# Two gated cross-attention layers on one core: the expert stage in two halves of the tokens, placed between the layers

**Trace summary.** How to read it: one execution, slowest core, us unless ns; L and a number is a source line. 1 busy time by engine, 2 the same in 40 slices (tenths; PEclk the granted TensorE clock), 3 DMA queues, 4 the chain that set the end, 5 groups by cost and what they waited for, 6 DMA issues and landing times.

```text
span 1486.7 us, 25975 instructions
## 1 busy us (share of the span) xinstructions
PE 1362.8 (92%) x7558; PEld 1147.8 (77%) x7560; DVE 981.8 (66%) x2389; ACT 851.0 (57%) x2233; POOL 864.2 (58%) x1042
## 2 busy tenths in 40 slices
PE   5789999999999999999999975689999999999836
PEld 4678888888888888888888752478888888888712
DVE  5256556566565665665665659757777777877886
ACT  3356565665565665665655532267767767767600
POOL 5476475475575674764854526256766766766333
PEclk9899999999999999999999996799999999999965
DMA  3011010010010110100100002011111111111001
GB/s 115 15 36 36 1 51 22 0 56 14 21 36 13 35 28 7 49 21 0 61 24 1 1 4 80 9 50 51 51 42 49 49 43 49 49 43 35 1 1 56
DMA packets 27381, 48.68 MB, mean 33 GB/s; under 512 B 3841, under 2 KB 3969, under 8 KB 27330
## 3 DMA queue, kind: packets, MB, share of 16 engines
q1 hardware_dynamic: 27330, 48.06, 10.3%
HBM read 45.95 MB, written 2.10 MB: 32 GB/s over the span
## 4 chain that ended last, share of the span: by engine, by line
PE 78%; DVE 10%; ACT 3%; issue 3%; POOL 1%; DMA 1%; DVEq 0%; SPq 0%; ACTq 0%; POOLq 0%
PE q_bank L277 9%; PE q_bank L279 9%; PE q_bank L278 9%; PE d_bank L277 6%; PE d_bank L279 6%; PE d_bank L278 6%; PE o_bank L277 4%; PE o_bank L279 4%; PE o_bank L278 4%; PE s_bank L895 3%; PE t_bank L484 3%; PE s_bank L277 2%; PE s_bank L279 2%; PE s_bank L278 2%; PE t_bank L318 2%
## 5 line engine op out<-in xcount | busy, mean ns | idle before, releaser
L427 POOL TENSOR_TENSOR probs<-probs,rs 128x512 f32<-128x512 f32 x128 | 133.2, 1041 | 212.3 <-DVE rs L716 212.3
L616 ACT ACTIVATE probs<-s_bank,nb,rq 128x320 f32<-128x320 f32 x256 | 156.5, 619 | 157.0 <-DVE nb L707 157.0
L277 PE MATMUL q_bank<-xT_lo,wq_hi 128*128 128x512 f32 x480 | 196.0, 408 | 4.7 <-DVE vc_lo L787 4.3
L279 PE MATMUL q_bank<-xT_hi,wq_hi 128*128 128x512 f32 x480 | 190.6, 397 | 0.0
L278 PE MATMUL q_bank<-xT_hi,wq_lo 128*128 128x512 f32 x480 | 190.5, 397 | 0.0
L293 POOL TENSOR_TENSOR rq<-rq_var,mhalf 128x8 f32<-128x8 f32 x64 | 105.6, 1651 | 96.4 <-DVE rq_var L326 96.3
L301 POOL TENSOR_TENSOR sq<-sq 128x512 f32<-128x512 f32 x64 | 82.6, 1291 | 126.7 <-ACT sq L309 126.6
L741 DVE TENSOR_TENSOR qT_lo<-q_bank,qT_hi 128x512 fp32r<-128x512 f32 x60 | 41.5, 691 | 166.4 <-ACT sq L309 166.4
L309 ACT ACTIVATE sq<-q_bank 64x512 f32<-64x512 f32 x240 | 142.2, 592 | 8.8 <-PE t_bank L318 6.0
L703 DVE TENSOR_REDUCE nmx<-s_bank 128x1 f32<-128x320 f32 x256 | 112.8, 482 | 2.0
L277 PEld LDWEIGHTS q_bank<-xT_lo,wq_hi 128*128 128x128 f32 x480 | 90.7, 189 | 28.1 <-DVE vc_lo L787 6.1
(11 more groups left out here) (284 smaller groups left out, 4267.8 us busy)
## 6 DMA issues: line engine op xcount, KB each, us to landing
raw_a<-in_wq SPq DMA_DIRECT2D x64, 256.0 KB, 2.7
raw_a<-in_wkv SPq DMA_DIRECT2D x32, 256.0 KB, 2.8
raw_o<-in_wo SPq DMA_DIRECT2D x32, 256.0 KB, 2.8
raw_o<-in_wo SPq DMA_DIRECT2D x8, 512.0 KB, 3.5
raw_a<-in_wo SPq DMA_DIRECT2D x8, 512.0 KB, 3.6
xs<-in_x SPq DMA_DIRECT2D x8, 256.0 KB, 5.0
out<-xs SPq DMA_DIRECT2D x8, 256.0 KB, 2.0
rows_in<-in_fw SPq DMA_DIRECT2D x1, 1024.0 KB, 5.7
```

Source lines behind the costliest of these rows:

```text
L277: pe.matmul(dst, lhs[0], rhs[1], start=start, stop=False)
L279: return pe.matmul(dst, lhs[0], rhs[0], start=False, stop=stop)
L427: pool.tensor_tensor(p2[:, :, 0:256], p2[:, :, 0:256], r2.to_broadcast([P, 2, 256]), ALU.mult)\
L616: act.activation(probs[:, par, j, 0:320], s_bank[j % 2][:, 0:320], ACT.Exp, bias=nb[:, par, j:j + 1], scale=rq[:, head, tile:tile + 1], ac ...
```

**Timings so far.**

- median of 3 runs: 1490.43 us (1485.66 to 1491.4)
- profiled execution, own time: 1488.44 us
- its span in the profile: 1486.7 us
- PE busy: 1362.8 us, 92%
- PEld busy: 1147.8 us, 77%
- DVE busy: 981.8 us, 66%
- POOL busy: 864.2 us, 58%
- ACT busy: 851.0 us, 57%
- mean granted TensorE clock: 0.958 of full speed

**Task.**

```python
x = x + tanh(g_xattn[0]) * xattn0(layernorm(x), ctx, ...)   # keys: 64 context rows and the 256 tokens
x = x + tanh(g_ffn[0]) * experts(layernorm(x), router_weight, router_bias, expert_bias)
x = x + tanh(g_xattn[1]) * xattn1(layernorm(x), ctx, mask, ...)   # keys: the 64 context rows
x = x + tanh(g_ffn[1]) * ffn1(layernorm(x), weight, bias)

def experts(flat, router_weight, router_bias, expert_bias):
    scores = softmax(flat @ router_weight.T + router_bias)   # 64 experts
    topk_w, topk_idx = top_k(scores, 8)
    w_dense = zeros(T, 64) with topk_w at topk_idx
    return flat * topk_w.sum(-1) + w_dense @ expert_bias

def ffn1(x, weight, bias):   # both rounded to 4-bit floats with a power-of-two scale for each 32 values
    return quantize_mxfp4(x) @ quantize_mxfp4(weight).T + bias
```

**Change tried.** The stage is cut into two halves of four token tiles. The half of tiles 0 to 3 is normalised, transposed and routed in the last two slots of layer 0 and its draining slots; the rest of it and the second half stand in the filling slots of layer 1 (slots -1,2 to -1,7), and so does the layer norm ahead of layer 1, with its transposes in (-1,4) and (0,0). The router's product gives tokens by experts at once, so that the transposes of logits fall away. The own-expert sum of tiles 0 and 1 stays one DVE instruction each; for tiles 2 to 7 ACT scales the rows and POOL adds them to `xs`. The rows of `fw` are rounded one tile at a time in groups 0 and 7 of layer 1, with their own buffers. The last output unit of layer 0 goes to another PSUM bank (`output_bank`). The parts shown are of, in this order, layer 0's POOL, PE and DVE, layer 1's POOL, PE, ACT and DVE, the weight rounding, and the functions of the expert stage.

```diff
+                if isinstance(g, int) and g * SLOTS + s >= UNITS - 3:
+                    i = g * SLOTS + s - (UNITS - 3)
+                    if i == 0:
+                        pool.wait_ge(L.kv_mm, KEY_TILES * GROUPS)
+                        pool.wait_ge(L.q_mm, UNITS)
+                    piece1(pool, layers[1], 0, i)
...
+                if at(g, s, LAST, 6):
+                    norm_pool(pool, 1, [0])
...
+                if at(g, s, GROUPS, 0):
+                    moe_router(pe, 0)
+                    moe_router(pe, 1)
...
+                if at(g, s, LAST, 7):
+                    for i in range(HT):
+                        moe_columns(pe, i)
+                if at(g, s, GROUPS, 0):
+                    moe_router(pe, 2)
+                    moe_router(pe, 3)
...
+                last = at(g, s, LAST, 7)
+                if last:
+                    inverse_sum(1)
+                    moe_normalize(dve, 0)
+                if at(g, s, GROUPS, 1):
+                    moe_largest(dve, 0)
+                    moe_chosen(dve, 0)
...
+                if at(g, s, -1, 2):
+                    moe_own_add(pool, 0)
+                if at(g, s, -1, 4):
+                    norm_pool(pool, 2, [0])
+                if at(g, s, -1, 5):
+                    moe_own_add(pool, 1)
...
+                if at(g, s, -1, 7):
+                    norm_pool(pool, 2, [1])
+                for i in range(WT):
+                    for part in range(2):
+                        if at(g, s, *W_ROUND[i][part]):
+                            weight_scaling(pool, i, part)
...
+                if at(g, s, -1, 2):
+                    moe_kept(pe, 0)
+                if at(g, s, -1, 4):
+                    for i in range(HT):
+                        moe_mix(pe, i)
+                    for i in range(HT, TILES):
+                        moe_columns(pe, i)
+                    for i in range(HT, TILES):
+                        moe_router(pe, i)
+                    for i in range(HT):
+                        pre1_columns(pe, i)
+                    pe.wait_ge(tr_lo, NCT + TILES + HT)
+                if at(g, s, -1, 5):
+                    moe_kept(pe, 1)
+                if at(g, s, -1, 6):
+                    for i in range(HT, TILES):
+                        moe_mix(pe, i)
...
+                if at(g, s, 0, 0):
+                    for i in range(HT, TILES):
+                        pre1_columns(pe, i)
+                    pe.wait_ge(tr_lo, NCT + 2 * TILES)
+                for i in range(WT):
+                    if at(g, s, *W_COLUMNS[i]):
+                        weight_columns(pe, i)
...
+                if at(g, s, -1, 2):
+                    moe_own_scaled(act, 0)
+                    moe_kept_copy(act, 0)
+                if at(g, s, -1, 4):
+                    for i in range(HT, TILES):
+                        moe_column_copy(act, i)
+                    moe_exp(act, 1)
+                    for i in range(HT):
+                        pre1_high(act, i)
+                if at(g, s, -1, 5):
+                    moe_kept_copy(act, 1)
+                    moe_own_scaled(act, 1)
+                if at(g, s, 0, 0):
+                    for i in range(HT, TILES):
+                        pre1_high(act, i)
+                for i in range(WT):
+                    if at(g, s, *W_COLUMNS[i]):
+                        weight_copy(act, i)
...
+                if at(g, s, -1, 2):
+                    stats(dve, 1, [1])
+                    moe_own(dve, 0)
+                    moe_normalize(dve, 1)
+                if at(g, s, -1, 4):
+                    moe_mixed(dve, 0)
+                    stats(dve, 2, [0])
+                    moe_largest(dve, 1)
+                    pre1_columns_dve(dve, 0)
+                    moe_chosen(dve, 1)
+                if at(g, s, -1, 6):
+                    moe_mixed(dve, 1)
+                if at(g, s, -1, 7):
+                    stats(dve, 2, [1])
+                if at(g, s, 0, 0):
+                    pre1_columns_dve(dve, 1)
...
+                for i in range(WT):
+                    for part in range(2):
+                        if at(g, s, *W_ROUND[i][part]):
+                            weight_rounding(dve, i, part)
...
-            units(WT // 2)
+            units(0)
...
+        W_LOAD = [(-1, 6), (0, 3), (0, 7), (7, 2)]
+        W_ROUND = [((0, 1), (0, 2)), ((0, 4), (0, 5)), ((7, 0), (7, 1)), ((7, 3), (7, 4))]
+        W_COLUMNS = [(0, 4), (0, 7), (7, 3), (7, 6)]
+        w_bank = o_bank[1][:, 256:512].bitcast(BF16)
...
+        def weight_rounding(dve, i, part):
+            if part == 0:
+                largest, twice, inverse = [fwm[:, j, :] for j in range(3)]
+                dve.wait_ge(fw_in, (i + 1) * 16)
+                link(dve, dve.tensor_reduce(largest, row_blocks(fwv[:, :]), AX.X, ALU.max, apply_absolute_value=True))
+                link(dve, dve.tensor_scalar(largest, largest, LEAST, None, ALU.max))
+                dve.tensor_scalar(inverse.bitcast(U32), largest.bitcast(U32), EXP_MASK, EXP_MASK, ALU.bitwise_and,
+                                  ALU.bitwise_xor)
+                link(dve, dve.tensor_scalar(twice.bitcast(U32), largest.bitcast(U32), EXP_MASK, None,
+                                            ALU.bitwise_and))
+                dve.tensor_scalar(twice, twice, 0.5, None, ALU.mult).then_inc(w_unit, 1)
+            else:
+                dve.wait_ge(w_scaled, i + 1)
+                link(dve, dve.tensor_scalar(fwv[:, :], fwv[:, :], 3.0, -3.0, ALU.min, ALU.max))
+                link(dve, dve.tensor_scalar(fwa[:, :].bitcast(U32), fwv[:, :].bitcast(U32), EXP_MASK, None,
+                                            ALU.bitwise_and))
+                link(dve, dve.tensor_scalar(fwa[:, :], fwa[:, :], 0.5, ROUND, ALU.max, ALU.mult))
+                dve.tensor_tensor(fwv[:, :], fwv[:, :], fwa[:, :], ALU.add).then_inc(w_rounded, 1)
+
+        def weight_scaling(pool, i, part):
+            if part == 0:
+                pool.wait_ge(w_unit, i + 1)
+                pool.tensor_tensor(row_blocks(fwv[:, :]), row_blocks(fwv[:, :]), row_wide(2), ALU.mult)\
+                    .then_inc(w_scaled, 1)
+            else:
+                pool.wait_ge(w_rounded, i + 1)
+                pool.tensor_tensor(fwv[:, :], fwv[:, :], fwa[:, :], ALU.subtract).then_inc(w_step, 1)
+                pool.wait_ge(w_step, i + 1)
+                wait(pool, w_mm, i)
+                pool.tensor_tensor(row_blocks(fwb[:, :]), row_blocks(fwv[:, :]), row_wide(1), ALU.mult)\
+                    .then_inc(w_quant, 1)
...
+        column_bank = [q_bank, s_bank[0], s_bank[1], q_bank, s_bank[1], q_bank, s_bank[0], s_bank[1]]
+        logit_bank = [s_bank[1], q_bank]
+        kept_bank = [q_bank, o_bank[0]]
+        mix_bank = [t_bank[0], t_bank[1], o_bank[0], d_bank, d_bank, t_bank[1], o_bank[0], q_bank]
+
+        wo_set = sem("wo_set")
+        own_scaled = sem("own_scaled")
+        own_done = sem("own_done")
+        OWN_POOL = [(2, 3), (4, 5, 6, 7)]
...
+        fT = [xf[0][:, :, h * 512:(h + 1) * 512] for h in range(2)]
+        moe_rows = [spare(xf[1], t % HT, t // HT) for t in range(TILES)]
...
+        def moe_load(sp, h):
+            sp.wait_ge(layers[0].s_mm, (UNITS - 4 + 4 * h) * 4)
+            sp.dma_start(rwT[h], rw).then_inc(moe_in[h], 16)
+            sp.dma_start(rb_row[h], rb.partition_broadcast(P)).then_inc(moe_in[h], 16)
+            sp.dma_start(ebs[h], eb).then_inc(moe_in[h], 16)
+
+        def moe_columns(pe, t):
+            pe.wait_ge(xn_ready, TILES + t + 1)
+            if t < HT:
+                pe.wait_ge(layers[0].q_lo, UNITS)
+                pe.wait_ge(layers[0].exp_done, UNITS * 4)
+                if t == HT - 1:
+                    pe.wait_ge(fT_ready, 1)
+            elif t == HT:
+                pe.wait_ge(lg_ready, 1)
+            elif t == HT + 2:
+                pe.wait_ge(layers[0].d_acc, UNITS)
+            elif t == TILES - 1:
+                pe.wait_ge(fT_ready, HT + 1)
+            for c in range(NC):
+                mm = pe.transpose(column_bank[t][:, c * P:(c + 1) * P], moe_rows[t][:, c * P:(c + 1) * P], ident[:, :])
+            mm.then_inc(fT_mm, 1)
+
+        def moe_router(pe, t):
+            h, i = t // HT, t % HT
+            pe.wait_ge(moe_in[h], 48)
+            pe.wait_ge(fT_ready, max(t + 1, 6) if h else max(t + 1, 3))
+            dst = logit_bank[h][:, i * EXPERTS:(i + 1) * EXPERTS]
+            for c in range(NC):
+                mm = pe.matmul(dst, fT[h][:, c, i * P:(i + 1) * P], rwT[h][:, c, :], start=c == 0, stop=c == NC - 1)
+            if i == HT - 1:
                 mm.then_inc(lg_mm, 1)
...
-            for t in range(TILES):
-                normalize(dve, 1, t).then_inc(xn_ready, 1)
-            units, rounded = ffn_rounding(dve)
-            dve.wait_ge(fw_in, 16)
-            units(0)
-            units(1)
-            rounded(0)
-            rounded(1)
```

(140 more changed lines are left out.)

255 lines of the change are left out of this document (91 added, 164 removed).

**Outcome.** The edit saved 1.6% of the run time.

The changed kernel takes 1464.37 us (median of 4 runs, 1459.88 to 1472.14) against 1488.93 us (4 runs, 1485.66 to 1491.4): a ratio of 0.9841, 95% interval 0.9801 to 0.9881. The profiled execution took 1464.75 us, with a span of 1463.0 us against 1486.7, so 23.7 us less in the two traces.

A forecast was written before the change was run, and what follows sets the result against it. Prediction: PE sets the time inside layers, DVE between them; 50 us gained less 19 us returned (drain 8, rounding 7, queue waits 4) nets 31 us, so 1459 us, range 1442 to 1477 us.

The forecast's parts named there:

- PE's filling of the next layer under DVE's expert work: Layer 1's filling, 18.8 us of mainly PE work, runs under the second half's mixing sums and layer norm: 15 us hidden.
- Rounding taken out of the stretch: Between the layers, rounding of the last weights on DVE, 897.1 to 913.4 us, leaves the stretch: 16.3 us gained.
- Own-expert sums: Between the layers, 11.6 us of DVE at 1.5 us each; six of eight leave DVE: 8.7 us gained.
- first half moved ahead: First half's normalising, transposes, router and choice move ahead of layer 0's last output or under its drain: 10 us gained.
- queue waits: In the in-order queues, a filling slot waits behind an expert step: 4 us lost.
- Rounding put into layer 1: About 16 us of DVE work in groups 0 and 7; fits largely in 0, nearly full DVE in 7: 7 us charged.
- The drain of layer 0: First half lengthens layer 0's last slots, where DVE and PE are already busy: about 8 us lost.
- The strong rival: Handovers stall slots: filling overlap (15) lost, layer 0's drain grows 25, rounding costs 16; about 1497 us; chance of slower 0.05.

**Why the prediction was right, and where its terms were off.**

The prediction said 1459 us in a range of 1442 to 1477; the kernel takes 1464.4, 24.6 us less than before where 31 were forecast. (Medians are meant where nothing else is said; a span is what the profile covered of one execution; a unit is what one slot of a layer computes, 64 to a layer, eight to a group.) The direction held, and so did the mechanism that it counted on most after the rounding: PE's filling of the next layer under DVE's expert work. Four terms of the sum were off, and their errors partly cancel, so the closeness of the total is in part luck.

**The main cause, measured.** The gain comes from weaving the expert stage into the end of layer 0 and the filling slots of layer 1, and most of it from one overlap: layer 1's filling (PE work) under the second half of the experts (DVE work). With the last weights rounded in neither kernel, the weaving takes the time from 1476.1 to 1455.5 us: 20.6 us (21.1 in the spans). With the whole expert stage put back ahead of the first query product of layer 1, and all else of the change kept, its rounding too, the kernel takes 1479.4 us against 1464.4: that overlap is worth 15.1 us by the medians, 13.9 by the spans and 12.5 by the first scores of unit 1 of layer 1. The prediction had counted 15 us for it, from the 18.8 us that the filling took alone. The rest, some 5 to 8 us, is for the halves, the narrower router product and the own-expert sums together; it was not taken apart further, but the last of the three is nothing (below). The prediction's own terms for this rest, less the longer drain and the waits of the queues, are 10 + 8.7 - 8 - 4 = 6.7 us: near it, though two of them were far off. The Trainium skill, page "Perfetto Trace Analysis", section "Optimization Strategy", says that where the busiest engine changes from one stretch to the next, interleaving the stretches may help; here DVE was busy 62.2 of the 70.0 us ahead of the filling and 5.3 of the filling's 18.8, and the runs agree, with 12.5 to 15.1 us for the overlap.

**Rounding taken out of the stretch, counted as 16.3 us.** With it left out, the kernel before gets 13.3 us faster (14.2 in the stretch between the layers), although the own-expert sums behind it also fell from 11.6 to 6.4 us. Without the rounding DVE reads the first router logits only 8.7 us earlier. The error of the step was to read busy time of DVE on the chain as time that would vanish: PE's router work ran beside the rounding, its logits were ready 7.0 us before DVE came for them, and without the rounding DVE waits 6.2 us for them. A second chain stood close behind the first.

**Own-expert sums, counted as 8.7 us.** With all eight back on DVE the changed kernel takes 1465.4 against 1464.4 us: no difference. The row of before (1511 ns each) was a price of company and not of the operation: POOL was splitting weights at the same time. Alone a sum takes 734 to 749 ns. With all eight on DVE in the changed kernel they take that too: what moved the price was the splitting going to the end of layer 0 and not the sums leaving DVE. Of the six that left, POOL's additions for the first two slow four norms beside them from 1.93 to 3.73 us, and the other four fall where DVE has idle time. The Trainium skill, page "Perfetto Trace Analysis", section "Optimizing Scalar/DVE Operations", warns that GPSIMD and DVE share an SBUF read port, so that moving operations between those two might not help. These runs agree that it does not help here (1465.4 against 1464.4 us); they show both engines slower side by side, and not the port itself.

Together the terms of the stretch between the layers (rounding out, filling hidden, own-expert sums, first half moved ahead) promised 50 us less 4 us of queue waits, 46 us. The traces have 38.6 at unit 1 of layer 1 (a lead of 35.1 us, and 3.5 us lost before the stretch began): 7.4 us too many.

**Rounding put into layer 1, charged 7 us.** It costs 8.8 us in the medians (1455.5 us without it); in the traces, the lead that layer 1 loses behind its unit 1 falls from 11.4 us to nothing without it. The prediction said that in the first group it fits largely, since DVE was busy 31.4 of 40 us there. Two thirds of that window (1020 to 1060 us) lie behind the first group, but units 1 to 7 alone read much the same, 35.8 of 47.8 us. The load fitted for the larger part; the place in a queue did not. Two operations of POOL (2.3 us) stood in its queue ahead of the norm of the keys, for which PE waited 3.2 us, with the lower clock after it. With these one slot later the first group lost 2.5 and not 5.7 us; the kernel took 1459.2 us, but its runs overlap those of the changed kernel. In the last group and its drain the rounding's share costs 5.5 us. The prediction argued there from DVE's 33.5 against PE's 32.1 of 40 us, and that window (1380 to 1420 us) is units 58 to 63 and 11 us of the drain: in the group's first half PE was busy 25.7 of 25.7 us before, and the lead holds until unit 59; the loss is in units 60 to 63, where DVE was the fuller engine, and behind them. So DVE's pace was the right argument, for half the group, and the sum was short: 7 us for both groups. Moving the rounding is worth only 13.3 - 8.8 = 4.5 us in net by the medians, and 2.6 by the spans.

**The drain of layer 0, charged 8 us.** It costs 3.5 us: PE, busy only 6.6 of the last 9.8 us before, had room for the first half (it is now busy 13.5 of 13.5 us). That error went the other way. In sum: 31 - 7.4 - 4.4 + 4.5 = 23.7 us, which is the difference of the two spans.

The strong rival, that each handover from engine to engine stalls the slots behind it, up to 1497 us, didn't come: the overlap kept 12.5 us or more of the filling's 18.8 and was not lost, the drain of layer 0 grew by 3.5 us and not by 25, and the rounding cost 11.4 us at most and not its full 16.

**What to carry to other kernels.**

Two stages bound by different engines are worth weaving even at the price of a long order of steps: look for the fill or drain of a pipeline next to a serial stage, and take the shorter of the two as the most that it can give (here 12.5 to 15.1 of 18.8 us). Before pricing an operation by its row, compare it with the same operation in quiet company; if a neighbour doubles it, try moving the neighbour first. Before counting an operation on the chain as time saved, look for the engine that works beside it and when its result is ready. When background work is put into slots, check the order in each engine's queue against what the pacing engine waits for next, and not only that the busy shares leave room.

**What the runs showed of the hardware.**

- DVE and POOL slowed each other here. An fp32 `scalar_tensor_tensor` of 128x512 took 1511 ns on the mean beside POOL's weight splitting, 857 ns where only part of it fell beside it, and 734 to 749 ns alone; a norm (`tensor_scalar`) 0.93 us each beside POOL's additions and 0.48 us without. POOL's own splitting took 1.49 and 1.59 us in the company of the sums, against 1.04 and 1.28 us.
- PE's granted clock was lower where it had few products. A mixing product (64 rows, 512 columns, fp32) took 1057 to 1138 ns on the mean with the whole stage ahead of the filling (granted 0.51 in that stretch), and 589 to 641 ns woven into the filling (granted 1.00). The same instructions between the layers took 43.0 us at a mean clock of 0.92 in the changed kernel, 44.1 us at 0.88 and 46.0 us at 0.81 in two kernels with the same products there: up to 3 us of such a stretch vary from one execution to the next, and the clock varies with them.
